# Layer 3's passes of a graph network: a ring of gathered rows with five turns of eight tiles in place of four

### What is the reference?

```python
def _gat_conv(x, W, a_src, a_dst, b, src, dst):
    n = x.shape[0]
    h = (x @ W).reshape(n, H, C_OUT)            # H = 4, C_OUT = 32
    e_src = jnp.sum(h * a_src[None], -1)
    e_dst = jnp.sum(h * a_dst[None], -1)
    e = jax.nn.leaky_relu(e_src[src] + e_dst[dst], SLOPE)
    m = jax.ops.segment_max(e, dst, num_segments=n)
    ex = jnp.exp(e - m[dst])
    denom = jax.ops.segment_sum(ex, dst, num_segments=n)
    att = ex / denom[dst]
    msg = h[src] * att[:, :, None]
    out = jax.ops.segment_sum(msg, dst, num_segments=n)
    return out.reshape(n, H * C_OUT) + b
...
out_fwd = _gat_conv(x, W1, a_src1, a_dst1, b1, src, dst)
out_bwd = _gat_conv(x, W2, a_src2, a_dst2, b2, src_t, dst_t)
return (1.0 - ALPHA) * out_fwd + ALPHA * out_bwd
```

### Which lines change?

The ring of gathered rows `eG` gets a fifth turn: 5 x 8 x 142 floats in each partition in place of 4 x 8 x 142. All that index it take the turn's number modulo 5, the ring's semaphores are five, and the gathers of a turn wait for the turn five earlier to be scaled, and not for the one four earlier. The areas `eR` and `eET`, which are carved out behind it, move to other places of the same size. The ring of one-hot matrices and the loop's stages stay as they are.

```diff
-RING = {"a": 8, "b": 4, "f": 4, "c": 8, "d": 4, "e": 4}
+RING = {"a": 8, "b": 4, "f": 4, "c": 8, "d": 4, "e": 5}
...
-        eG = room(fe, 4, 8, TW3)
-        eGb = eG.rearrange("p a b c -> p (a b c)").bitcast(BF16).rearrange("p (a b c) -> p a b c", a=4, b=8)
+        eG = room(fe, 5, 8, TW3)
+        eGb = eG.rearrange("p a b c -> p (a b c)").bitcast(BF16).rearrange("p (a b c) -> p a b c", a=5, b=8)
...
-        def came(eng, g, r, ring):
-
-            eng.wait_ge(s_ring[r], ring[r] + 128 * (g // 4 + 1) if isinstance(g, int) else (g - r) * 32 + (ring[r] + 128))
+        def came(eng, g, ring):
+
+            eng.wait_ge(s_ring[g % 5], ring[g % 5] + 128 * (g // 5 + 1))
 
         def e_po(po, p, o):
...
                 for i in range(2):
-                    po.wait_ge(S.r, at.r + 2 * g - 7 + i)
+                    po.wait_ge(S.r, at.r + 2 * g - 9 + i)
                     if i == 1:
-                        po.wait_ge(S.z, at.z + g - 3)
+                        po.wait_ge(S.z, at.z + g - 4)
                     for k in range(4 * i, 4 * i + 4):
                         t = 8 * g + k
                         po.indirect_dma_start(
-                            out=eG[:, g % 4, k, :], out_offset=None, in_=tab[TW3],
-                            in_offset=bass.IndirectOffsetOnAxis(ap=IDX[:, o, t:t + 1], axis=0)).then_inc(s_ring[g % 4], 16)
+                            out=eG[:, g % 5, k, :], out_offset=None, in_=tab[TW3],
+                            in_offset=bass.IndirectOffsetOnAxis(ap=IDX[:, o, t:t + 1], axis=0)).then_inc(s_ring[g % 5], 16)
...
-                    ve.tensor_tensor(eE, eG[:, re_, :, 132:136], eS2[:, :, 0, :], ALU.add).then_inc(S.e2, 1)
+                    ve.tensor_tensor(eE, eG[:, ge % 5, :, 132:136], eS2[:, :, 0, :], ALU.add).then_inc(S.e2, 1)
...
-                            i = ac.activation(eR[:, q, k, 33 * h:33 * h + 33], eG[:, r, k, 33 * h:33 * h + 33], ACT.Copy,
+                            i = ac.activation(eR[:, q, k, 33 * h:33 * h + 33], eG[:, g % 5, k, 33 * h:33 * h + 33], ACT.Copy,
...
-                    came(pe, g, r, ring)
+                    came(pe, g, ring)
                     pe.wait_ge(S.ot, at.ot + g)
                     for k in range(8):
-                        t = pe.transpose(PS[0:12, 4, 64 * k:64 * k + 64].bitcast(BF16), eGb[:, r, k, 272:284], identb)
+                        t = pe.transpose(PS[0:12, 4, 64 * k:64 * k + 64].bitcast(BF16), eGb[:, g % 5, k, 272:284], identb)
```

More of the change, by code:

```diff
@@ L1557, in body @@
                     ve.wait_ge(S.ag, at.ag + ge - 1)
-                    ve.tensor_tensor(R4(eR[:, re_ % 2, 6:8, 0:132]), R4(eG[:, re_, 6:8, 0:132]),
+                    ve.tensor_tensor(R4(eR[:, re_ % 2, 6:8, 0:132]), R4(eG[:, ge % 5, 6:8, 0:132]),
                                      eEX[:, re_, 24:32].rearrange("p (k h) -> p k h", h=4).unsqueeze(3).broadcast_to([128, 2, 4, 33]),
```

### What does the profiler show before the change?

The page is one execution under the profiler, slowest core; times in us unless marked ns, Lnnn a source line. Parts: engine busy times, 40 slices in busy tenths (PEclk is TensorE's granted clock), DMA queues, the critical chain, the costliest instruction groups (busy, mean ns, idle before and its releaser), DMA issues. The chain is left out here.

```text
span 11822.6 us, 182142 instructions
## 1 busy us (share of the span) xinstructions
PE 8182.0 (69%) x47949; PEld 6566.7 (56%) x47949; DVE 8126.2 (69%) x31101; ACT 5076.1 (43%) x14757; POOL 7702.8 (65%) x7673
## 2 busy tenths in 40 slices
PE   7895777666656777555545555788886677767776
PEld 5675777544436777444434554666665444545554
DVE  9765888655556777655562222688887788878888
ACT  4553444322224444222231111466665566646665
POOL 2445777677766777677757777355653677747775
PEclk8876666655556667666567677899998666556566
DMA  1112222355542222578844444344443444434443
GB/s 17 9 20 55 53 53 53 74 130 130 128 110 60 53 53 53 134 203 205 205 131 130 132 131 128 101 145 146 147 146 100 132 134 134 133 105 134 133 134 114
DMA packets 712736, 1297.08 MB, mean 110 GB/s; under 512 B 196563, under 2 KB 369073, under 8 KB 711217
## 3 DMA queue, kind: packets, MB, share of 16 engines
q0 software_dynamic: 282368, 575.57, 22.4%
q1 hardware_dynamic: 388992, 615.05, 16.6%
q10 hardware_dynamic: 40368, 94.82, 2.1%
HBM read 1050.01 MB, written 234.74 MB: 109 GB/s over the span
## 5 line engine op out<-in xcount | busy, mean ns | idle before, releaser
L615 POOL DMA_INDIRECT WK<-tab,IDX x4640 | 4624.3, 997 | 1688.7 <-issue 1345.2
L1454 POOL DMA_INDIRECT B<-tab,IDX x1856 | 1774.7, 956 | 848.5 <-issue 507.3
L615 POOL DMA_INDIRECT H<-tab,IDX x928 | 878.9, 947 | 644.1 <-DVE H L1260 346.4
L1473 DVE TENSOR_REDUCE WK<-PS 128x4 f32<-128x1024 f32 x928 | 1130.4, 1219 | 190.9 <-PE PS L1599 188.6
L1584 ACT ACTIVATE B<-B 128x33 f32<-128x33 f32 x5568 | 1211.2, 308 | 8.0
L839 ACT ACTIVATE WK<-WK 128x128 f32<-128x128 f32 x1856 | 592.6, 390 | 1289.5 <-DMA WK<-tab,IDX 1265.9
L921 PE MATMUL PS<-WK 128*128 128x129 f32 x3712 | 744.2, 362 | 429.6 <-DVE WK L974 208.8
L1632 PEld LDWEIGHTS PS<-B,H 128*128 128x128 f32 x3712 | 819.8, 330 | 283.0 <-issue 274.3
L1632 PE MATMUL PS<-B,H 128*128 128x132 f32 x3712 | 880.7, 430 | 87.3 <-DVE ACC L1486 87.3
L921 PEld LDWEIGHTS PS<-WK 128*128 128x128 f32 x3712 | 638.3, 259 | 527.1 <-DVE WK L974 268.0
L921 PE MATMUL PS<-WK,B 128*128 128x129 f32 x3712 | 829.1, 394 | 12.1 <-ACT WK L1160 8.5
(11 more groups left out here) (426 smaller groups left out, 19037.9 us busy)
## 6 DMA issues: line engine op xcount, KB each, us to landing
H<-onehots SPq DMA_DIRECT2D x232, 768.0 KB
B<-onehots SPq DMA_DIRECT2D x232, 384.0 KB
onehots<-B ACTq DMA_DIRECT2D x232, 384.0 KB
WK<-tab,IDX POOLq DMA_INDIRECT x4640
onehots<-WK SPq DMA_DIRECT2D x232, 256.0 KB
B<-onehots SPq DMA_DIRECT2D x232, 256.0 KB
WK<-onehots SPq DMA_DIRECT2D x232, 256.0 KB
onehots<-B SPq DMA_DIRECT2D x232, 128.0 KB
```

Of the source, the lines that this page charges most:

```text
L615: po.indirect_dma_start(out=G[:, g % n, k, :], out_offset=None, in_=table, in_offset=bass.IndirectOffsetOnAxis(ap=IDX[:, idx, t:t + 1], ax ...
L1454: po.indirect_dma_start(out=eG[:, g % 4, k, :], out_offset=None, in_=tab[TW3], in_offset=bass.IndirectOffsetOnAxis(ap=IDX[:, o, t:t + 1], ...
L1473: ve.tensor_reduce(eM2[:, g, b:b + 2, 2 * i:2 * i + 2, 1] if isinstance(g, int) else eM2[:, bass.ds(g, 1), b:b + 2, 2 * i:2 * i + 2, 1].re ...
```

### How long did it take before?

| | before |
|---|---|
| time, median of 3 runs | 11817.26 us (11806.25 to 11823.86) |
| the profiled execution, span | 11822.6 us |
| GpSimd (POOL) busy | 7702.8 us, 65% |
| VectorE (DVE) busy | 8126.2 us, 69% |
| TensorE (PE) busy | 8182.0 us, 69% |
| ScalarE (ACT) busy | 5076.1 us, 43% |
| the gathers of layer 3's passes (L1454), first and last start | 9193.4 and 11747.8 us |

### What happened to the run time?

The edit hardly moved the run time (-0.45%).

| | before | after |
|---|---|---|
| time, median | 11812.72 us (11806.25 to 11823.86, 4 runs) | 11760.04 us (11756.54 to 11762.01, 4 runs) |
| ratio | | 0.9955, 95% interval 0.9941 to 0.9969 |
| the profiled execution, span | 11822.6 us | 11760.3 us |
| mean turn, pass 1 / pass 2 | 10.557 / 10.546 us | 10.276 / 10.285 us |

The kernel became 53 us faster, 0.45% (37 to 70 us by the interval). The two profiled executions lie 62.3 us apart. Layer 3's first gather starts at 9193.4 us before and at 9194.5 us after, so all of it comes from the two passes.

A forecast was written before the change was run, and what follows sets the result against it. The prediction took GpSimd's gathers, held by release waits, to bound layer 3's turns, with GpSimd's 10.06 us the limit afterwards. Of 96 us excess waits about 90 are kept: 11817 - 90 = 11727 us, range 11705 to 11770.

The forecast's parts named there:

- What bounded the kernel before: Layer 3's passes: GpSimd tightest, eight gathers costing 10.06 us of a 10.53 us turn, the rest waiting for ScalarE's release.
- What the fifth turn removes: Layer 3's gathers: the excess of release waits over issue gap, 156.1 - 60 = 96 us over both passes.
- these 96 us: Excess release waits of layer 3's gathers, 0.41 us a turn; about 90 us expected kept, some lost to jitter.
- The next limit: Layer 3's turn after the change: GpSimd issuing without pause at 10.06 us, VectorE close behind at 9.91 us.
- the way to no gain: VectorE and TensorE, chained through PSUM, can't hold 10.1 us a turn: 11817 to 11840 us; within 0.2% 0.07, slower 0.02.
- The prediction's 9.91 us: VectorE's limit in layer 3, read from a turn in which it hardly waited, 9810.49 to 9820.40.
- The prediction's 10.53 us: Length of a turn in layer 3's passes before the change, from 1000 us for 95 turns.
- Slower by contention or a lower clock: Layer 3's VectorE-TensorE chain, slowed once gathers come closer: turn stays 10.5 us or rises 0.1 us; slower 0.02.

### Why was the prediction right about the direction and gave the gain too large?

The prediction said that late gathers set the turn of layer 3's passes, that a fifth turn of buffers would free them, and that 90 us in all would come back, which is 0.39 us in each of the 232 turns. The kernel became 53 us faster (37 to 70 us by the interval), and the profiled executions, which lie 62.3 us apart, show the mean turn going from 10.55 to 10.28 us. The time, 11760 us, lay within the stated range of 11705 to 11770 us, near its slow end. The main cause: the fifth turn took away the lateness of the gathers, and the turn then came to rest at 10.245 us, on a step between VectorE and TensorE, and not at GpSimd's 10.06 us.

**What bounded the kernel before: right.** GpSimd issued eight gathers in 8 x (0.952 + 0.306) = 10.06 us, busy for the first and idle for the second of the two times, then in many turns waited for the place of four turns earlier, and TensorE waited at its transposes for the rows, 177.6 us in 1000 us. Two runs show that this lateness, and nothing else of the change, carried the gain. With the new memory layout and the ring left at four turns, the time was 0.9992 of before. With the ring left at four turns and the eighth gather of a turn left out, it was 0.9933 of before, the wait at the transposes fell to 4.8 us in 1000 us, and the turn to 10.24 us, at least as short as with five turns.

**What the fifth turn removes: right in kind.** The gathers' waits for ScalarE's release went from 156.1 us to 47.7 us, or, after taking off the issue gap of 0.306 us each, from 96 to 10 us.

**That these 96 us would come back as time: too large.** GpSimd's pace counts only while GpSimd is the last to be ready. Some of the idle time that it lost became a head start: its last gather in each pass starts 29 us ahead of VectorE's last scan in place of 20 us (29.0 against 19.6 us in the second pass, 29.1 against 20.0 us in the first). From a pass's first gather to its last it took 41.4 us less in the first pass and 39.4 us less in the second; 18.5 of these 80.8 us are head start and no gain, and 62.3 us are the gain. The busy time of the gathers grew by 8 us as well (1774.7 to 1782.7 us).

**The next limit, where the prediction failed.** It took GpSimd's unbroken 10.06 us a turn as the limit after the change, with VectorE behind it at 9.91 us. The limit that came up is a step that goes through two engines: VectorE's last add into ACC, TensorE's sums by node (16 matmuls in the records, 3.86 us), TensorE's first two spreads, VectorE's first maximum of the next turn. From 9300 to 10300 us, with the change, the turn is 10.245 us. From the end of the add to the maximum the step takes 4.91 us in the turn read, and VectorE has other work for 4.57 us of them and idles for the rest. Three runs show that this step holds the turn:

- With five turns of buffers and seven gathers in place of eight, GpSimd's work was down to 8.8 us a turn, and the turn stayed at 10.242 us. GpSimd was no bound.
- With five turns of buffers and half of the sums left out, the turn went down to 10.10 us, GpSimd's pace, and TensorE again waited for gathered rows in each turn. The sums were in the bounding step.
- With both left out, the turn was 9.80 us and VectorE waited for nobody in 1000 us. That is VectorE's own limit, and it, too, lies below 10.24 us.

A sixth turn of buffers, last, gave no shorter turn than five (10.28 and 10.27 us over the two passes).

The prediction was near to this step: it named the chain of VectorE and TensorE as the way to no gain, in case that chain could not hold 10.1 us a turn. It could not, but it held 10.245 us, which was still below the 10.55 us of before, so most of the gain stayed. The prediction's 9.91 us for this limit came from one turn. That turn, in the kernel before, had its four spreads done in 1.04 us, at a mean granted clock of 0.97, nearly all of it the 2.4 GHz level, and the step took 4.59 us. A few turns earlier there are longer turns in the same kernel in which TensorE did not wait for rows (the kernel before: start, duration, idle before):

```profile
9736.35 1.88 PE L1599 MATMUL PS<-B 27*128 27x512 bf16 x4
9746.68 1.88 PE L1599 MATMUL PS<-B 27*128 27x512 bf16 x4
9749.99 1.02 PE L1622 MATMUL PS<-WT,B 128*12 128x128 bf16 x8
9752.99 0.29 DVE L1486 TENSOR_TENSOR ACC<-ACC,PS 128x132 f32 x1
9757.22 1.88 PE L1599 MATMUL PS<-B 27*128 27x512 bf16 x4
9758.28 1.23 DVE L1473 TENSOR_REDUCE WK<-PS 128x4 f32<-128x1024 f32 x1 [0.42 <-PE PS L1599]
```

Here the four spreads take 1.88 us and the turn is 10.33 and 10.54 us long, the starts of 9736.35, 9746.68 and 9757.22 apart. In the last of them the step takes 5.00 us, from 9753.28 to 9758.28. Both kinds of turn were there to be read before the change was made. An estimate from these rows: the mean of 9.91, 10.33 and 10.54 us is 10.26 us, and 232 turns of 10.26 in place of 10.55 us are 67 us.

Two smaller things. The prediction's 10.53 us for the turn before was a count of 95 turns in 1000 us; the starts of VectorE's scan, one in each turn, give 10.557 us. And VectorE's own limit is 9.80 us by the run with both left out, and not 9.91 us.

**Slower by contention or a lower clock:** the prediction gave these as what would keep the chain of VectorE and TensorE from 10.1 us a turn. Contention does not show, and on average the clock did not fall. The gather's median stayed at 952 ns (its mean went from 956 to 961 ns), the median of VectorE's maximum went from 1217 to 1219 ns, and the mean granted clock from 9300 to 10300 us rose, from 0.61 to 0.66. But within the step the clock was lower than in the turn that the prediction read. With the change the first maximum starts 0.97 us after the spreads do, which take 1.36 us (9818.64 to 9819.61), and in the turn that was read 0.65 us after them, where they take 1.04 us (9819.75 to 9820.40). That is the 0.32 us between 4.91 and 4.59 us.

By its share of busy time, the engine to work on would have been another. The Trainium skill says in "Perfetto Trace Analysis", section "Identifying the Most-Contended Engine", that the most contended engine is the one with the highest occupancy. In this kernel before the change VectorE was busy for 886 us of the 1000 us from 9300 on and GpSimd for 724 us, yet GpSimd's own limit of 10.06 us a turn was above VectorE's of 9.80 us, because 0.306 us of idle issue gap goes with each gather. Here the measurement decides against reading the occupancy alone.

### What carries over to other kernels?

Before a buffer is added for a producer, compute the next limit not only engine by engine (busy time plus the gaps that go with every instruction) but also along each step that passes from one engine to another and back once in a turn, and read that step in several turns, at each of the clock levels that occur. A wait of the producer that goes away is time only down to that limit; what is left of it becomes a head start, which shows as a longer distance from the producer's last instruction to the consumer's. To find which limit stands, take a little work off one engine at a time: a turn that does not move acquits the engine.

### What did the runs show of the hardware that was not expected?

TensorE's clock changes within each turn, and after the change it does so at nearly the same point of every turn looked at. Stretches of 1 us of the kernel after the change, around the sums that start at 9814.85 and the spreads that start at 9818.64; the granted clock is the third number from the end:

```profile
9814.60:9815.60 1.00, 0.75 (x3) 0.78 (x4) 1.00 (x3) 0.00 (x0) 0.95 (x1) 0.50 0.36 73
9816.60:9817.60 1.00, 1.00 (x6) 1.00 (x6) 0.86 (x3) 1.00 (x6) 0.69 (x2) 0.50 0.18 36
9818.60:9819.60 1.00, 1.00 (x4) 0.36 (x4) 0.63 (x3) 1.00 (x6) 0.74 (x1) 0.63 0.30 73
9819.60:9820.60 1.00, 0.89 (x18) 0.47 (x16) 0.99 (x1) 1.00 (x6) 0.95 (x1) 1.00 0.82 101
9822.60:9823.60 1.00, 0.08 (x1) 0.08 (x2) 1.00 (x2) 0.48 (x1) 0.69 (x2) 0.58 0.56 186
```

The Trainium skill says in "TensorE: Matmul & The Clock Gate", section "Part 1: The HAM clock gate", that the gate knows two states only, half rate and full rate; the trace agrees, with 0.50 and 1.00, and the 0.63 and 0.58 are stretches in which the state changed. In six turns of this kernel from 9706 to 9758 us, and in the one shown, the four spreads take 1.25 to 1.36 us, between the 1.03 us at full clock and the 1.88 us at half clock. In the six turns of the kernel before from 9704 to 9758 us they take 1.03 or 1.88 us.

The steady turn is the same within 0.007 us in four kernels: 10.245 us with the change, 10.242 and 10.249 us with seven gathers and rings of five and four, 10.247 us with the ring of six. All four have the step between VectorE and TensorE in common, at the same mean granted clock of 0.66 to 0.67, and that alone would make them equal. That the turn is held there by the clock, a shorter turn meeting the spreads ahead of the rise and so being drawn out again, would fit these numbers as well, but no run tested it. With half of the sums the granted clock was 0.50 on average from 9300 to 10300 us, and the kernel was faster all the same: there the spreads were not in the step that set the turn, and their 1.88 us, in place of 1.25 to 1.36 us, cost nothing.
